# Adding mi onto x1 by accumulating DMAs in place of POOL's additions, in a graph layer followed by a mixture of experts

**Profiler page.** How to read it: one execution, slowest core, us unless ns; L and a number is a source line. 1 busy time by engine, 2 the same in 40 slices (tenths; PEclk the granted TensorE clock), 3 DMA queues, 4 the chain that set the end, 5 groups by cost and what they waited for, 6 DMA issues and landing times.

```text
span 427.5 us, 11721 instructions
## 1 busy us (share of the span) xinstructions
PE 407.5 (95%) x3386; PEld 396.3 (93%) x3386; DVE 328.3 (77%) x869; ACT 253.8 (59%) x606; POOL 290.9 (68%) x315
## 2 busy tenths in 40 slices
PE   8899999999999999988999999999999999999990
PEld 5699999999999999978889999899999999999990
DVE  4859988888888888877867778879777877886650
ACT  5854444444445555346477786586678776866670
POOL 5266788888888888867346756657676667666552
PEclk9999999999999999999999999999999999999997
DMA  7973444444444441137445554352363524231110
GB/s 258 341 277 102 149 148 150 149 149 149 150 150 139 156 151 51 54 102 237 134 124 192 149 178 136 100 183 77 96 214 92 173 67 125 80 89 38 49 51 3
DMA packets 40486, 57.86 MB, mean 135 GB/s; under 512 B 4734, under 2 KB 29182, under 8 KB 40448
## 3 DMA queue, kind: packets, MB, share of 16 engines
q1 hardware_dynamic: 29536, 35.22, 26.2%
q0 software_dynamic: 6624, 16.92, 11.0%
q10 hardware_dynamic: 4288, 5.25, 3.8%
HBM read 38.07 MB, written 20.62 MB: 137 GB/s over the span
## 4 chain that ended last, share of the span: by engine, by line
PE 38%; POOL 23%; issue 16%; DMA 12%; DVE 3%; SPq 2%; POOLq 2%; ACT 2%; DVEq 0%; ACTq 0%
PE ao_ps L606 15%; POOL expert_rows L1207 10%; POOL x L1199 8%; PE pj_ps L595 8%; PE pi_ps L595 7%; DMA out<-y,tok 6%; DMA rt<-expert_rows 4%; POOL rs L1182 3%; PE zt_ps L585 2%; PE pi_ps L500 2%; PE pj_ps L500 2%; PE ao_ps L521 2%; DMA b_t<-L_ffn_b_cols 2%; POOL out L1164 1%; DVE y L986 1%
## 5 line engine op out<-in xcount | busy, mean ns | idle before, releaser
L1164 POOL DMA_INDIRECT out<-y,tok x72 | 76.1, 1056 | 70.4 <-DVE y L986 58.2
L1207 POOL DMA_INDIRECT expert_rows<-x,slot_i x64 | 69.0, 1079 | 18.4 <-issue 16.6
L969 DVE TENSOR_TENSOR hl_<-hr,hh 128x256 fp32r<-128x256 f32 x144 | 60.1, 426 | 18.6 <-ACT hh L760 14.2
L671 ACT ACTIVATE mj_h<-pj_ps,rs 128x264 fp32r<-128x264 f32 x64 | 30.7, 482 | 65.2 <-PE pj_ps L500 63.6
L757 ACT ACTIVATE hr<-pj_ps,b_t 128x256 f32<-128x256 f32 x72 | 34.2, 476 | 59.0 <-PE pj_ps L595 59.0
L521 PE MATMUL ao_ps<-mj_h,adj_h 128*128 128x264 f32 x256 | 64.9, 284 | 0.0
L521 PE MATMUL ao_ps<-mj_l,adj_h 128*128 128x264 f32 x256 | 64.9, 284 | 0.0
L1199 POOL TENSOR_TENSOR x<-xin,mi 128x528 f32<-128x528 f32 x32 | 44.8, 1400 | 11.9 <-ACT xin L682 11.8
L1256 POOL TENSOR_TENSOR res<-rt,b_sb 128x512 f32<-128x512 f32 x33 | 43.4, 1315 | 13.1 <-DVE hl_ L969 8.8
L521 PEld LDWEIGHTS ao_ps<-mj_h,adj_h 128*128 128x128 f32 x256 | 48.3, 189 | 0.0
L521 PEld LDWEIGHTS ao_ps<-mj_l,adj_h 128*128 128x128 f32 x256 | 48.2, 188 | 0.0
(11 more groups left out here) (184 smaller groups left out, 1346.3 us busy)
## 6 DMA issues: line engine op xcount, KB each, us to landing
rt<-expert_rows SPq DMA_DIRECT2D x38, 260.0 KB
xt<-x_t SPq DMA_DIRECT2D x16, 512.0 KB, 4.9
xin<-x SPq DMA_DIRECT2D x16, 512.0 KB, 4.1
stage<-L_ffn_W ACTq DMA_DIRECT2D x10, 512.0 KB, 4.5
stage<-L_ffn_W SPq DMA_DIRECT2D x6, 512.0 KB, 8.3
expert_rows<-filling SPq DMA_DIRECT2D x9, 260.0 KB, 2.9
out<-y,tok POOLq DMA_INDIRECT x72
stage<-adj_t SPq DMA_DIRECT2D x2, 512.0 KB, 7.4
```

Of the source, the lines that this page charges most:

```text
L969: dve.tensor_tensor(hl_[:, c, :], hr[:, c, :], hh[:, c, :].bitcast(F32), ALU.subtract).then_inc(s_hl, 1)
L1164: pool.indirect_dma_start(out=out_rows, out_offset=bass.IndirectOffsetOnAxis(ap=tokens.bitcast(U32), axis=0), in_=values, in_offset=None, ...
L1207: pool.indirect_dma_start(out=rows, out_offset=bass.IndirectOffsetOnAxis(ap=slot_i[b % 2][:, t:t + 1].bitcast(U32), axis=0), in_=x1[b % X1 ...
```

**Old kernel.**

| what | before |
|---|---|
| median time | 428.47 us |
| profiled execution: its own time, its span | 429.28 us, 427.5 us |
| busy share PE, DVE, ACT, POOL | 95%, 77%, 59%, 68% |
| PE, POOL busy between 110 and 125 us | 15.00, 12.61 of 15.00 us |
| POOL additions of mi (L1199) | 32 of 1400 ns mean, 44.8 us |
| POOL indirect scatters (L1207) | 64 of 1079 ns mean, 69.0 us |
| chain that ended last | PE 38%, POOL 23%, issue 16%, DMA 12% |
| x loads (L335): issue to landing | 4.1 us median |
| DMA rate from 22.5 to 25.5 us, two slices | 391, 401 GB/s |

**Reference program.**

```python
# x: (16, 512, 256), adj: (512, 512)
def gnn(x, adj, W, b):
    Wi, Wj = W[:, :Din], W[:, Din:]
    mi = einsum('bkd,od->bko', x, Wi)
    mj = einsum('bkd,od->bko', x, Wj)
    a = adj.astype(x.dtype)
    deg = a.sum(axis=1)
    return deg[None, :, None] * (mi + b) + einsum('ij,bjo->bio', a, mj)

def ffn(x, W1, b1, W2, b2, Wg, bg):      # 8 experts, one per token
    idx = argmax(xf @ Wg + bg, axis=-1)
    for e in range(8):
        y = relu(xf @ W1[e] + b1[e]) @ W2[e] + b2[e]
        out = where((idx == e)[:, None], y, out)

x = x + gnn(layernorm(x), adj, ...)
x = x + ffn(layernorm(x), ...)
```

**Change tried.** POOL's addition of `xin` and `mi` into `x1` is gone. SP loads x a second time, straight into columns E to E+D of `x1`; ScalarE writes the eight gate columns into `x1` instead of `xin`; POOL issues a DMA that adds `mi` onto `x1`, one for each half batch, with a wait for the x load, for the gate columns, for the token numbers and for the same half's DMA of the batch before. `xin` now only serves the statistics and is free when VectorE has read it. The new x1 loads of batches 0 and 1 stand in SP's list ahead of the loads of `b2`, the first experts' weights and `xt` of batch 2.

```diff
-        xin = [sb(f"xin{i}", [P, NT, GX]) for i in range(XINS)]
+        xin = [sb(f"xin{i}", [P, NT, D]) for i in range(XINS)]
...
             def load_x(b):
                 if b >= XINS:
-                    sp.wait_ge(s_q, 2 * (b - XINS + 1))
+                    sp.wait_ge(s_ve1, b - XINS + 1)
...
+            def load_x_into_x1(b):
+                if b >= X1S:
+                    sp.wait_ge(s_sc[b % 2], scattered(b - X1S))
+                sp.dma_start(x1[b % X1S][:, :, E:GX], x[b].rearrange("(t p) d -> p t d", p=P)).then_inc(s_x1x[b % X1S], 16)
...
             load_x_transposed(1)
             load_x(1)
+            load_x_into_x1(0)
             load_x(2)
+            load_x_into_x1(1)
...
             for b in range(2, B):
+                if b >= X1S + 3:
+                    load_x_into_x1(b - 3)
                 load_x_transposed(b)
                 if b + 1 < B:
                     load_x(b + 1)
+                if b < X1S:
+                    load_x_into_x1(b)
+            for b in range(B - 3, B):
+                load_x_into_x1(b)
...
-                        act.wait_ge(s_q, 2 * (b - 1))
+                        act.wait_ge(s_q[0], accumulated(b - 2))
+                        act.wait_ge(s_q[1], accumulated(b - 2))
+                    if b >= X1S:
+                        act.wait_ge(s_gate, GATE * (b - X1S) + 1)
...
-                act.activation(xin[b % XINS][:, t, 0:E], pi_ps[t % 2][:, GX:GX + E], ACT.Copy).then_inc(s_xg, 1)
+                act.activation(x1[b % X1S][:, t, 0:E], pi_ps[t % 2][:, GX:GX + E], ACT.Copy).then_inc(s_xg, 1)
...
-                dve.wait_ge(s_q, 2 * b + i // HALF + 1)
+                dve.wait_ge(s_q[i // HALF], accumulated(b))
...
-            def add_mi(b, h):
+            def accumulate_mi(b, h):
                 ts = slice(h * HALF, (h + 1) * HALF)
                 pool.wait_ge(s_xg, NT * b + HALF * (h + 1))
-                pool.wait_ge(s_x[b % XINS], loads(b, XINS))
-                if h == 0 and b >= X1S:
-                    pool.wait_ge(s_sc[b % 2], scattered(b - X1S))
-                pool.tensor_tensor(x1[b % X1S][:, ts, 0:GX], xin[b % XINS][:, ts, :], mi[b % 2][:, ts, :], ALU.add).then_inc(s_q, 1)
+                pool.wait_ge(s_x1x[b % X1S], loads(b, X1S))
+                pool.wait_ge(s_no, b + 1)
+                if b >= 1:
+                    pool.wait_ge(s_q[h], accumulated(b - 1))
+                hold(pool)
+                pool.dma_start(x1[b % X1S][:, ts, 0:GX], mi[b % 2][:, ts, :], accum_op=ALU.add).then_inc(s_q[h], 16)
```

More of the change, by code:

```diff
@@ L233, in moe_gnn_kernel @@
         s_mi, s_xg = sem("mi_scaled"), sem("gate_columns_of_x")
-        s_q = sem("x_plus_mi")
+        s_x1x = [sem(f"x_loaded_into_x1_{i}") for i in range(X1S)]
+        s_q = [sem(f"mi_accumulated_onto_x1_half{i}") for i in range(2)]
         s_ao = sem("aggregated")
@@ L306, in loads, with accumulated @@
             return 16 * (b // buffers + 1)
+        def accumulated(b):
+            return 16 * (b + 1)
         def scattered(b):
@@ L333, in load_x @@
                 if b >= XINS:
-                    sp.wait_ge(s_q, 2 * (b - XINS + 1))
-                sp.dma_start(xin[b % XINS][:, :, E:], x[b].rearrange("(t p) d -> p t d", p=P)).then_inc(s_x[b % XINS], 16)
+                    sp.wait_ge(s_ve1, b - XINS + 1)
+                sp.dma_start(xin[b % XINS][:], x[b].rearrange("(t p) d -> p t d", p=P)).then_inc(s_x[b % XINS], 16)
+            def load_x_into_x1(b):
+                if b >= X1S:
+                    sp.wait_ge(s_sc[b % 2], scattered(b - X1S))
+                sp.dma_start(x1[b % X1S][:, :, E:GX], x[b].rearrange("(t p) d -> p t d", p=P)).then_inc(s_x1x[b % X1S], 16)
             for o in range(KD):
@@ L812, in statistics1 @@
                 for h in range(2):
-                    dve.bn_stats(st1[:, h, :], xin[b % XINS][:, h * HALF:(h + 1) * HALF, E:].rearrange("p t d -> p d t")).then_inc(s_bn1, 1)
+                    dve.bn_stats(st1[:, h, :], xin[b % XINS][:, h * HALF:(h + 1) * HALF, :].rearrange("p t d -> p d t")).then_inc(s_bn1, 1)
                 dve.wait_ge(s_bn1, 2 * (b + 1))
@@ L1213, in _ @@
                 if s >= 1:
-                    add_mi(s - 1, 1)
+                    accumulate_mi(s - 1, 1)
                 if s >= 2:
@@ L1218, in _ @@
                     scatter_rows(s - 3)
-                add_mi(s, 0)
+                accumulate_mi(s, 0)
                 if s + 1 < B:
                     scale1(s + 1)
-            add_mi(B - 1, 1)
+            accumulate_mi(B - 1, 1)
             scatter_rows(B - 3, range(1))
```

**Forecast.** The prediction took TensorE as the floor of stage one's 16 steps of about 10.7 us, with no gain there. It added only the start's loss: 428.5 + 2.2, about 430.7 us, range 427.5 to 439.

**Outcome.** Run time went up by 3.9%.

The changed kernel takes 445.51 us (median of 5 runs, 443.3 to 452.45) against 428.96 us for the kernel before (5 runs, 426.88 to 430.83): ratio 1.039, 95% interval 1.034 to 1.044. It is slower by about 17 us.

The account below looks back on a forecast made before the run.

Parts of the forecast that it names:

- TensorE sets the pace of the steady steps, and taking two additions off POOL buys nothing: Stage one: TensorE is full, 10.28 us for four tiles; removing two 1.33 us additions a step buys no time.
- the rival by which POOL sets the pace: Stage one: POOL paces, an issue costs 0.9 us, freeing 0.8 us a step; 420 us; faster by over 0.5%: 0.13.
- A DMA issue costs POOL 1.3 us, a tie with the addition: Each step on POOL: two added DMA issues, estimated 1.3 us each, against two removed additions of 1.33 us.
- The start loses 2.2 us, as two more x loads stand ahead of the transposed x of batch 2: Start: two 0.52 MB loads delay x_t of batch 2 by 2.7 us; with 0.46 us left, TensorE loses about 2.2.
- The sum lands some 4 us after its issue, just when VectorE wants it: Steady step, half 0: DMA sum starts at 116.55, lands about 121.7 by the loads' 4.1 us, when VectorE wants it.
- Nothing is lost at the turn from the 16 steps to stage two: Turn to stage two: no term given; the sum held only the start's 2.2 us on 428.5.
- the forecast's own start, 116.55 us: Steady step, half 0: the accumulating DMA would start where POOL's addition starts, at 116.55 us.

Follow-up runs that it names:

- The second trace: Trace of a second execution of the changed kernel itself, nothing further changed; that execution took 447.27 us.

**Why the prediction was wrong.**

The prediction was 430.7 us with a range of 427.5 to 439, from a loss at the start alone; the kernel took 445.51 us against 428.96 before.

- **TensorE sets the pace of the steady steps, and taking two additions off POOL buys nothing.** Right. An undisturbed step takes 10.8 us after the change as before (10.74), one tile 2.59 against 2.57 us. With the DMA made a plain copy, each held POOL for only 0.78 us instead of the addition's 1.40, and the steps still took 10.8 us, so the rival by which POOL sets the pace falls.
- **A DMA issue costs POOL 1.3 us, a tie with the addition.** Right: 1.30 us mean.
- **The start loses 2.2 us, as two more x loads stand ahead of the transposed x of batch 2.** Right in its mechanism, mis-sized: step 2 (each of the 16 steps of stage one takes one batch) began 6.6 to 6.8 us late. That transposed x reached ScalarE 5.5 us later (33.74 against 28.21) instead of 2.7. Two things were missed: SP issued that load 3.1 us later (20.55 against 17.44), since issuing the loads ahead of it took longer (1.18 and 2.70 us for the two new ones, 2.40 instead of 0.85 for one load of weights), and the first accumulating DMAs, at 22.7 and 25.8 us, fall into the same crowded time. With the second load of x but POOL adding in place of the DMA, step 2 was late by 4.4 us, twice the forecast; with the accumulating DMAs but one load of x, by 2.1.
- **The sum lands some 4 us after its issue, just when VectorE wants it.** This is the step that failed. It took the landing of a plain load in a kernel whose DMA engines were 40% busy, and it didn't add up what the change puts on those engines. By the estimates from the queues' shares, an accumulating DMA of 264 KB holds all 16 engines for 1.74 us, and the second load of 0.52 MB for 1.69 us ((32.3% of 430.3 - 26.2% of 427.5) / 16, with that load added alone). One step has two of the first and one of the second: 5.2 us more in 10.74, which takes the share from 0.40 to 0.88; 0.85 was measured. The same sum gives 0.56 with the second load alone, 0.72 with the accumulating DMAs alone and 0.69 with the second load and plain copies; 0.54, 0.74 and 0.68 were measured. With both, at 0.85, the accumulating DMA landed after 6.6 us, at times after 9.5, VectorE waited 19 to 20 us in all for it, TensorE stood still behind VectorE (5.5 to 8 us in the wait for `chosen`, VectorE's choice of experts), and 8 to 12 us were lost in the middle of stage one.
- **Nothing is lost at the turn from the 16 steps to stage two.** The prediction had no term for it, and gave no reason. The change lost 3.4 to 4 us there; the accumulating DMAs with one load of x lost 4.0, the second load alone nothing. Why the turn is late stays open.

How late a sum may land can be read from the trace before. In one step POOL began the addition for the first half at 105.91 us, and VectorE took that half up at 111.71:

```profile
105.91 1.34 POOL L1199 TENSOR_TENSOR x<-xin,mi 128x528 f32<-128x528 f32 x1
```

```profile
111.71 0.43 DVE L832 TENSOR_TENSOR x<-ao_ps,x 128x264 f32<-128x264 f32 x1
```

That leaves 5.8 us. (From the forecast's own start, 116.55 us, a landing after 4.1 us is at 120.65, not 121.7, and so had more room than was said.) The median landings of the plain copy (4.8 us) and of the accumulating DMA without the second load (5.2) lie inside it, that of the change (6.6) outside.

The Trainium skill, page "DMA: Bandwidth & Descriptors", section "Anatomy of one DMA — SWDGE (gpsimd) path", gives a fit of about 2.0 us plus the bytes over 436 GB/s, by which I estimate 2.6 us for this size. The plain copy's fastest landing here, 2.5 us, agrees; the accumulating DMA's fastest was 3.8 us and its median 6.6, so for it the measurement decides.

The main cause of the slowdown is thus the accumulating DMA's time on the DMA engines, on top of the second load of x. With the second load alone, POOL adding in place, the kernel took 430.35 us (ratio 1.006); with the accumulating DMA alone, x loaded once, 433.44 us (1.011); with both 445.51 us (1.039). With both, but the DMA made a plain copy of the same bytes, stage one had no stalls and was 4.2 us late at its last step instead of 14.5 to 18.5. That both parts are needed is shown by these times; that they act through the busy share of the DMA engines is argued from the shares. The rival is that the second x load waits for a scatter of rows to free its buffer of x1, and that scatter lands late as well: with six buffers of x1 in place of four that wait left the chain, and the kernel still took 440.51 us against 427.18. It may hold some 3.5 to 5 us of the loss; the runs don't settle how much.

**What to carry to other kernels.**

Before work moves from an engine to DMAs, add up the time of the DMA engines over one step of the pipeline as is done for any engine, and not only the bytes: here an accumulating DMA cost an estimated 1.74 us of them against 0.70 for a plain copy of its size, and two additions of 2.2 and 5.3 us alone cost 17 together, with the engines 0.85 busy. A landing time read where the engines are 0.40 busy (4.1 us) didn't hold at 0.85. And where TensorE is without gaps, as here, relief for POOL has nothing to give, so any new wait is a loss. To see what a later landing costs, read how long after its issue the data are wanted: 5.8 us in this kernel.

**What the runs showed of the hardware that was not expected.**

- The accumulating form of the same DMA made 272 packets instead of 86, held the 16 engines for an estimated 1.74 us instead of 0.70, landed after 6.6 us instead of 4.8 (medians, with the second x load in both), and kept POOL for 1.30 us instead of 0.78.
- A stall costs twice. In one of them TensorE stood still for 3.5 us, to 95.0 us, and then worked at a granted clock of 0.50, its level of 1.2 GHz, until 100.5 us; from 101 us the clock was 1.00, 2.4 GHz. In the 15 us from 95 on it started 108 matmuls instead of 126. The second trace shows the same level from 128 to 130 us, after a stop of 2.1 us that ended at 125.8 us. After the stop of 3.02 us at the start its matmuls began 0.22 us apart instead of 0.12, at a granted clock of 0.50, up to 39.0 us.
- SP's issue of a DMA is not a fixed cost: an x load took 0.37 us to issue in the steady steps of the kernel before, and in the kernel after up to 3.68 us at the start, where the profile gives the DMA engines a share above 1.0 (1.06 to 1.15 between 23 and 32 us).
